# Adding the experts' rows to the output in the scatter DMA instead of on VectorE at the end

**Trace summary.** How to read it: one execution, slowest core, us unless ns; L and a number is a source line. 1 busy time by engine, 2 the same in 40 slices (tenths; PEclk the granted TensorE clock), 3 DMA queues, 4 the chain that set the end, 5 groups by cost and what they waited for, 6 DMA issues and landing times.

```text
span 323.4 us, 8407 instructions
## 1 busy us (share of the span) xinstructions
PE 236.2 (73%) x2763; PEld 209.1 (65%) x2763; DVE 211.2 (65%) x802; ACT 174.6 (54%) x380; POOL 162.1 (50%) x209
## 2 busy tenths in 40 slices
PE   3872285689999979999987210099999999999200
PEld 2761253468888767878876210099999999999100
DVE  4567677455777899998998776056566565565056
ACT  2515372488886667878777210046666666666100
POOL 0063599401111276548758777316666666676400
PEclk9965587999999999999999755589999999999855
DMA  8981000000003012102111123123333333331197
GB/s 145 397 356 24 0 10 1 2 0 2 0 2 63 13 50 68 49 19 74 56 38 60 58 67 115 43 68 101 90 90 92 93 78 83 94 83 36 34 359 255
DMA packets 25585, 26.45 MB, mean 82 GB/s; under 512 B 8001, under 2 KB 22134, under 8 KB 25160
## 3 DMA queue, kind: packets, MB, share of 16 engines
q1 hardware_dynamic: 19376, 15.86, 17.1%
q0 software_dynamic: 3680, 6.88, 6.7%
q10 hardware_dynamic: 2488, 3.18, 2.9%
HBM read 14.90 MB, written 9.63 MB: 76 GB/s over the span
## 4 chain that ended last, share of the span: by engine, by line
PE 45%; DVE 25%; issue 8%; POOL 6%; DVEq 5%; DMA 5%; ACT 4%; SPq 1%; POOLq 0%; ACTq 0%
PE ps L1003 6%; PE ps L1005 6%; PE ps L1004 6%; PE ps L1158 5%; POOL xbuf L426 5%; DVE nmax L779 4%; PE ps L1215 4%; PE ps L1214 4%; PE ps L1213 4%; DVE wall L919 3%; PE ps L1112 2%; PE ps L1022 2%; PE ps L1174 2%; DVEq L718 2%; DMA xin<-ybuf 2%
## 5 line engine op out<-in xcount | busy, mean ns | idle before, releaser
L444 POOL DMA_INDIRECT ybuf<-yb,xin x59 | 58.0, 982 | 40.5 <-issue 29.7
L970 DVE SCALAR_TENSOR_TENSOR xTl<-ps,xTh 128x512 f16<-128x512 f32 x59 | 40.8, 691 | 35.8 <-ACT xTh L599 35.7
L599 ACT ACTIVATE xTh<-ps 128x512 f16<-128x512 f32 x59 | 35.2, 597 | 44.5 <-PE ps L1005 44.5
L1158 PE MATMUL ps<-v,probT 128*128 128x128 f32 x392 | 50.7, 281 | 4.3 <-DVE h L847 4.1
L1158 PEld LDWEIGHTS ps<-v,probT 128*128 128x128 f32 x392 | 45.9, 191 | 6.9 <-DVE h L847 5.0
L1004 PE MATMUL ps<-xeT,wall 128*128 128x128 f16 x236 | 43.6, 222 | 0.0
L1003 PE MATMUL ps<-xeT,wall 128*128 128x128 f16 x236 | 43.6, 222 | 0.0
L1005 PE MATMUL ps<-xeT,wall 128*128 128x128 f16 x236 | 43.6, 222 | 0.0
L433 POOL TENSOR_TENSOR rstd<-veps,mhalf_c 128x1 f32<-128x1 f32 x28 | 15.9, 568 | 53.4 <-DVE veps L867 53.3
L1215 PE MATMUL ps<-wall,xTh 128*128 x236 | 42.6, 219 | 0.0
L1213 PE MATMUL ps<-wall,xTh 128*128 x236 | 42.6, 219 | 0.0
(11 more groups left out here) (219 smaller groups left out, 642.3 us busy)
## 6 DMA issues: line engine op xcount, KB each, us to landing
wall<-in_w SPq DMA_DIRECT2D x2, 2048.0 KB, 10.1
xin<-xbuf SPq DMA_DIRECT2D x59, 65.0 KB, 1.8
rowB<-in_w SPq DMA_DIRECT2D x1, 1792.0 KB, 16.1
ybuf<-yb,xin POOLq DMA_INDIRECT x59, 2.3
rowB<-rowA SPq DMA_DIRECT2D x4, 192.0 KB, 2.5
prob<-ybuf SPq DMA_DIRECT2D x2, 384.0 KB, 5.7
yTh<-ybuf SPq DMA_DIRECT2D x2, 384.0 KB, 7.2
probT<-ybuf ACTq DMA_DIRECT2D x2, 384.0 KB, 7.9
```

Source lines behind the costliest of these rows:

```text
L444: pool.indirect_dma_start(ybuf, bass.IndirectOffsetOnAxis(ap=xin[:, n % RING, ROW - 1:ROW].bitcast(I32), axis=0), yb[:, n % RING, :], None ...
L599: nc.scalar.activation(huh[:, n % HR, :], ps[:, n % 4, :], ACT.Relu).then_inc(huh_ready, 1)
L970: own.scalar_tensor_tensor(hul[:, n % HR, :], ps[:, n % 4, :], 0.0, huh[:, n % HR, :], ALU.max, ALU.subtract).then_inc(hul_ready, 1)
L1158: last = mm(ps[:, 6, 0:P], probT[:, u, i * P:(i + 1) * P], v32[:, b * T + i, :], start=(i == 0), stop=(i == T - 1))
```

**Starting point.**

- median of 3 runs: 325.48 us (325.34 to 329.51)
- time of the profiled execution: 325.27 us
- its span in the profile: 323.4 us
- busy: TensorE: 236.2 us (73%)
- busy: VectorE: 211.2 us (65%)
- busy: ScalarE: 174.6 us (54%)
- busy: GpSimd: 162.1 us (50%)
- 59 scatters to `ybuf` on GpSimd, busy: 58.0 us, 982 ns each
- first and last `weigh` begin at: 214.9 us and 300.9 us
- mean DMA rate over the span: 82 GB/s

**Task.**

```python
def _L0_ffn_ref(x, W_router, W1, b1, W2, b2):
    TOP_K = 2
    B, T, C = x.shape
    E = W_router.shape[1]
    x_flat = x.reshape(B * T, C)
    logits = x_flat @ W_router
    probs = jax.nn.softmax(logits, axis=-1)
    topk_p, topk_i = jax.lax.top_k(probs, TOP_K)
    topk_p = topk_p / topk_p.sum(axis=-1, keepdims=True)
    combine = (jax.nn.one_hot(topk_i, E, dtype=x_flat.dtype) * topk_p[..., None]).sum(axis=1)
    out = jnp.zeros_like(x_flat)
    for e in range(E):
        h = jax.nn.relu(x_flat @ W1[e] + b1[e])
        y = h @ W2[e] + b2[e]
        out = out + combine[:, e:e + 1] * y
    return out.reshape(B, T, C)
...
h = _L0_tok_ref(x, L0_tok_W, L0_tok_b, L0_tok_effective_scale)
h = h + _L0_attn_ref(_layernorm(h, axis=-1), ...)
h = h + _L0_ffn_ref(_layernorm(h, axis=-1), ...)
return h
```

**Change tried.**

`ybuf`, its loads and the sums are gone, and with them `results`. The output tensor gets 1024 more rows, which take the padding and are cut off on the host. SyncE stores `h` of each of the 4 rows to the output as its last tile has been normalised, while attention and routing go on for the others, and once all output rows are written, `give_back` scatters each step's rows into the output with `compute_op=ALU.add`. The row number that a token carries is now that of its output row.

Both rows of one token may not be added at the same time. Within one expert all rows are different, so scatters of one expert may overlap; for each step, a new table `tab_wait` holds 16 times the number of steps before its expert, plus 16. SyncE waits (`allow`) until `landed` has that count and then counts up `permit`, for which `give_back` waits. The leftover steps form a ninth group with rows of their own. `allow` of step n - 8 stands ahead of `load_rows` of step n on SyncE. The results `yb` now have a place of their own for every step (in `v32`, the old ring, and `h`), so a load waits for the `weigh` of 12 steps earlier instead of a landed scatter. VectorE copies the row numbers of each step out of `xin` (`row_no`). One scatter of zeros to padding rows goes ahead of the first.

```diff
+LAG = 8
+SPARE = NS - 2 * B * N // S
+OUT_ROWS = B * N + S + SPARE * S
...
+        def yb(n):
+
+            return v32[:, n, :] if n < NT else yb_sb[:, n - NT, :] if n < NT + RING else h[:, n - NT - RING, :]
...
-        def results(eng, side):
-
-            for r in range(RING):
-                eng.wait_ge(yb_free[r], 16 * len(range(r, NS, RING)))
-            y = ybuf.rearrange("(b n k) d -> b n (k d)", b=B, k=2)
-            mine = [i for i in range(len(PIECES)) if i % 2 == side]
-            if side:
-                eng.dma_start(y_last, y[:, N - LAST:N, :].rearrange("b p d -> p b d")).then_inc(yin_ready[-1], 16)
-            for i in mine:
-                b, t = PIECES[i]
-                eng.dma_start(yin[b].rearrange("p i k d -> p i (k d)")[:, t:t + 3, :],
-                              y[b, 0:N - LAST, :].rearrange("(p i) d -> p i d", i=T - 1)[:, t:t + 3, :])\
-                    .then_inc(yin_ready[i], 16)
-            if not side:
-                eng.wait_ge(last_ready, 1)
-                eng.dma_start(out[:, N - LAST:N, :].rearrange("b p d -> p b d"), h_last).then_inc(st_out, 16)
-            for i in mine:
-                b, t = PIECES[i]
-                eng.wait_ge(sum_ready, i + 1)
-                eng.dma_start(out[b, 0:N - LAST, :].rearrange("(p i) d -> p i d", i=T - 1)[:, t:t + 3, :],
-                              h[:, b * T + t:b * T + t + 3, :]).then_inc(st_out, 16)
-            eng.wait_ge(st_out, 16 * (len(PIECES) + 1))
+        def out_rows(b):
+
+            return out[b * N:b * N + N - LAST, :].rearrange("(p i) d -> p i d", i=T - 1)
...
             for g, (a, z) in enumerate(GROUPS):
                 sp.wait_ge(x2l_ready, z)
                 sp.dma_start(rowB[:, a:z, 0:P], rowA[:, a:z, 0:P]).then_inc(dup_ready[g], 16)
+                if z % T == 0:
+                    b = z // T - 1
+                    sp.wait_ge(o_used, z)
+                    sp.dma_start(out_rows(b), h[:, b * T:z - 1, :]).then_inc(out_ready, 16)
+            sp.dma_start(out[0:B * N, :].rearrange("(b n) d -> n b d", b=B)[N - LAST:N, :, :],
+                         h[:].rearrange("p (b t) d -> p b t d", b=B)[0:LAST, :, T - 1, :]).then_inc(out_ready, 16)
...
             def load_rows(n):
 
-                row = sp.value_load(tab_row[0:1, n:n + 1], min_val=0, max_val=DUMMY)
+                row = sp.value_load(tab_row[0:1, n:n + 1], min_val=0, max_val=DUMMY + (SPARE - 1) * S)
                 if n >= RING:
-                    sp.wait_ge(yb_free[n % RING], 16 * (n // RING))
+                    sp.wait_ge(y_ready, n - RING + 1)
...
+            def allow(n):
+
+                earlier = sp.value_load(tab_wait[0:1, n:n + 1], min_val=BASE, max_val=BASE + 16 * NS)
+                sp.wait_ge(landed, earlier)
+                sp.sem_inc(permit, 1)
+
             sp.wait_ge(table_ready, 1)
-            for n in range(NS):
-                load_rows(n)
-
-
-            results(sp, 0)
+            for n in range(NS + LAG):
+                if n >= LAG:
+                    allow(n - LAG)
+                if n < NS:
+                    load_rows(n)
+            sp.wait_ge(landed, BASE + 16 * NS)
+            sp.wait_ge(out_ready, 16 * N_OUT)
...
+            def add_rows(row_nos, y):
+
+                pool.indirect_dma_start(out, bass.IndirectOffsetOnAxis(ap=row_nos, axis=0), y, None,
+                                        bounds_check=OUT_ROWS - 1, oob_is_err=True, compute_op=ALU.add)\
+                    .then_inc(landed, 16)
+
             def give_back(n):
 
                 pool.wait_ge(y_ready, n + 1)
-                pool.indirect_dma_start(
-                    ybuf, bass.IndirectOffsetOnAxis(ap=xin[:, n % RING, ROW - 1:ROW].bitcast(I32), axis=0),
-                    yb[:, n % RING, :], None,
-                    bounds_check=2 * B * N - 1, oob_is_err=False).then_inc(yb_free[n % RING], 16)
+                pool.wait_ge(permit, n + 1)
+                add_rows(row_no[:, n:n + 1], yb(n))
+
+            pool.wait_ge(out_ready, 16 * N_OUT)
+            add_rows(pad_row[:, ROW - 1:ROW].bitcast(I32), pad_row[:, 0:P])
...
+            own.tensor_scalar(tab_wait[:], sj[:], 16.0, float(BASE), ALU.mult, ALU.add)
...
                 own.tensor_copy(xeT[:, n % HR, :], ps[:, 4 + n % 2, 0:S].bitcast(F16)).then_inc(xe_ready, 1)
+                own.tensor_copy(row_no[:, n:n + 1], xin[:, n % RING, ROW - 1:ROW].bitcast(I32))
...
-            dve.wait_ge(yin_ready[-1], 16)
-            for k in range(2):
-                own.tensor_tensor(h_last, h_last, y_last.rearrange("p b (k d) -> p b k d", k=2)[:, :, k, :], ALU.add)
-                done = dve.drain()
-            done.then_inc(last_ready, 1)
-            for i, (b, t) in enumerate(PIECES):
-                dve.wait_ge(yin_ready[i], 16)
-                hb = h[:, b * T + t:b * T + t + 3, :]
-                own.tensor_tensor(hb, hb, yin[b][:, t:t + 3, 0, :], ALU.add)
-                dve.drain()
-                own.tensor_tensor(hb, hb, yin[b][:, t:t + 3, 1, :], ALU.add).then_inc(sum_ready, 1)
```

More of the change, by code:

```diff
@@ L46 @@
 PACK = 8
-NOWHERE = 16384
 WC = 512
@@ L164, in build @@
         packf, tab_pack = sb("packf", [P, NW]), sb("tab_pack", [P, NW], I32)
-        tab_row = sb("tab_row", [P, NSP], I32)
+        tab_row, tab_wait = sb("tab_row", [P, NSP], I32), sb("tab_wait", [P, NSP], I32)
         tab_pad = sb("tab_pad", [P, E], I32)
@@ L170, in build @@
         xeT = sb("xeT", [P, HR, 2 * S], F16)
-        yb = sb("yb", [P, RING, P])
+        yb_sb = sb("yb", [P, RING, P])
+        row_no = sb("row_no", [P, NS], I32)
         w10_sb = [rowB[:].rearrange("p t c -> p (t c)")[:, k * WC:(k + 1) * WC] for k in range(E - 1)]
@@ L177, in build @@
         hul = xTl[:, 0:HR * HC * S].rearrange("p (u c) -> p u c", u=HR)
[L178 to L185, removed]
+        def yb(n):
+            return v32[:, n, :] if n < NT else yb_sb[:, n - NT, :] if n < NT + RING else h[:, n - NT - RING, :]
+        xbuf = nc.dram_tensor("xbuf", [DUMMY + SPARE * S, ROW], F32, kind="Internal").ap()
         mx_dram = nc.dram_tensor("mx_dram", [P * 5], F32, kind="Internal").ap()
-        ybuf = nc.dram_tensor("ybuf", [2 * B * N, P], F32, kind="Internal").ap()
-        (ld_tab, ld_wb, ld_filt, ld_small, ld_w1, ld_w10, ld_w2, st_out) = map(sem, (
-            "ld_tab", "ld_wb", "ld_filt", "ld_small", "ld_w1", "ld_w10", "ld_w2", "st_out"))
+        (ld_tab, ld_wb, ld_filt, ld_small, ld_w1, ld_w10, ld_w2) = map(sem, (
+            "ld_tab", "ld_wb", "ld_filt", "ld_small", "ld_w1", "ld_w10", "ld_w2"))
         ld_seg = [sem(f"ld_seg{b}") for b in range(B)]
@@ L220, in build @@
             "xe_mm", "xe_ready", "h_mm", "huh_ready", "hul_ready", "e_mm", "y_ready"))
[L221 to L225, removed]
+        landed, permit, out_ready = sem("landed"), sem("permit"), sem("out_ready")
+        N_OUT = B + 3
+        BASE = 16
         C_G, C_V, C_R, C_1, C_2 = range(5)
@@ L245, in z_bank @@
             return 6 if b == 1 else 2
+        spare = xin[:, 0:SPARE, :]
         def store_pad(eng, row0):
             eng.dma_start(xbuf[row0, :], pad_row[:]).then_inc(pads_stored, 16)
-        def results(eng, side):
-            for r in range(RING):
-                eng.wait_ge(yb_free[r], 16 * len(range(r, NS, RING)))
-            y = ybuf.rearrange("(b n k) d -> b n (k d)", b=B, k=2)
-            mine = [i for i in range(len(PIECES)) if i % 2 == side]
-            if side:
-                eng.dma_start(y_last, y[:, N - LAST:N, :].rearrange("b p d -> p b d")).then_inc(yin_ready[-1], 16)
-            for i in mine:
-                b, t = PIECES[i]
-                eng.dma_start(yin[b].rearrange("p i k d -> p i (k d)")[:, t:t + 3, :],
-                              y[b, 0:N - LAST, :].rearrange("(p i) d -> p i d", i=T - 1)[:, t:t + 3, :])\
-                    .then_inc(yin_ready[i], 16)
-            if not side:
-                eng.wait_ge(last_ready, 1)
-                eng.dma_start(out[:, N - LAST:N, :].rearrange("b p d -> p b d"), h_last).then_inc(st_out, 16)
-            for i in mine:
-                b, t = PIECES[i]
-                eng.wait_ge(sum_ready, i + 1)
-                eng.dma_start(out[b, 0:N - LAST, :].rearrange("(p i) d -> p i d", i=T - 1)[:, t:t + 3, :],
-                              h[:, b * T + t:b * T + t + 3, :]).then_inc(st_out, 16)
-            eng.wait_ge(st_out, 16 * (len(PIECES) + 1))
+        def out_rows(b):
+            return out[b * N:b * N + N - LAST, :].rearrange("(p i) d -> p i d", i=T - 1)
         block = ctx.enter_context(nc.Block())
@@ L307, in _ @@
             sp.wait_ge(pad_const, 1)
-            store_pad(sp, slice(DUMMY, DUMMY + S))
+            sp.dma_start(xbuf[DUMMY:DUMMY + SPARE * S, :].rearrange("(j p) c -> p j c", p=P), spare).then_inc(pads_stored, 16)
+            sp.dma_start(out[B * N:B * N + S, :], pad_row[:, 0:P]).then_inc(out_ready, 16)
+            sp.dma_start(out[B * N + S:OUT_ROWS, :].rearrange("(j p) c -> p j c", p=P), spare[:, :, 0:P])\
```

(25 more changed lines are left out.)

**Forecast.** It took TensorE to pace the expert steps, with a chain of its own at the end: 325.5 - 18.2 (end removed) + 3 (fences left over) + 1 (longer last landing) = 311.3 us; predicted 311 us, between 307 and 322 us.

**Outcome.** Slower: a run takes 8.7% more time than it did.

The change makes the kernel slower: 355.73 us (median of 4, 354.66 to 357.55) against 327.5 us (median of 4, 325.34 to 329.66), a ratio of 1.087 with a 95% interval of 1.076 to 1.098. The median of the kernel before stood at 325.48 us while it had three runs (325.34, 325.48 and 329.51 us); a fourth of 329.66 us moved it. The profiled execution took 356.3 us, and its span is 354.4 us against 323.4 us before.

The account below looks back on a forecast made before the run.

Parts of the forecast that it names:

- GpSimd has about 0.22 us of slack in a step: Expert steps: GpSimd can scatter every 1.29 us behind TensorE's 1.51, so 59 steps give back up to 13 us.
- 3 us for the steps: Expert steps: of 16 us for eight fences, up to 13 us is given back, so about 3 us remain.
- The rival in the prediction: Expert steps: adding costs GpSimd 60% more, 1.87 us a step, near 338 us; slower by over 2% had chance 0.08.
- The chance given to slower: Whole kernel: a chance of 0.08 that the change makes it slower by over 2%.
- 0.3 us for the hop over SyncE at a fence: Change of expert: after the last scatter lands, the hop over SyncE to the next scatter takes an estimated 0.3 us.
- About 2 us a fence, eight fences: Changes of expert: waiting for an adding scatter's landing, estimated at 3 us, costs 2 us a fence, 16 us for eight.
- The change takes 18.2 us off the path: Kernel end: loads, sums and stores after the last landing at 305.2 us go from the 323.4 us span, saving 18.2 us.
- The stores of h, moved into attention: Attention: the DMA engines have room there for the stores of h, so nothing is counted for them.

**Why the prediction was wrong.**

**The main cause.** The forecast was 311 us, and 355.73 us was measured. GpSimd's row of 59 scatters became the longest chain of the kernel and grew by 40.7 us, from 87.04 to 127.75 us, while removing the final loads and sums shortened the end by 11.3 us only. Two things make the row long. An adding scatter occupies GpSimd for 1.56 us instead of 0.98 us, and with 0.30 us between two that is 1.87 us a step, where TensorE needs 1.51 us: 21.9 us of the 40.7. And at the eight changes of expert, where GpSimd must wait until all scatters of earlier experts have landed (a fence), the next scatter starts about 4.2 us after the last: 18.8 us more than eight paces. With the fences left out the span came down by 18.2 us (354.4 to 336.2), with plain scatters instead of adding ones by 12.9 us (to 341.5). The latter is less than 21.9 us because plain scatters do not fall back to 1.51 us here: a third cost, below, holds most of them at 1.72 us.

**"GpSimd has about 0.22 us of slack in a step", the step that failed.** The prediction took the 1.29 us that a plain scatter needs back to back as the pace of the adding one as well, and let 59 steps give back up to 13 us of fence waits. So it counted 3 us for the steps, where the row of scatters and its later start took 42.3 us. Adding turned slack into a deficit of 0.36 us a step. The rival in the prediction had this mechanism (60% more work, 1.87 us a step, about 338 us). Its pace was right; its total was 18 us short, since it counted 1 us a fence where 2.3 us over the pace were measured, and let the last landing end the kernel. The chance given to slower, 0.08, was much too small. The rows of before held no duration of an adding scatter, and nothing supported taking it as equal to a plain one. The change also moves a scatter's 65 KB in other pieces: over the whole kernel the software queue moved 10,432 packets for 7.40 MB, and with plain scatters in place of adding ones 3,712 for the same 7.40 MB, so adding costs 112 more packets in each of 60 scatters. Whether the packets are what makes GpSimd's part longer was not tested.

**The same step, once more: slack is no use if the permission comes late.** Even with plain scatters the fence waits were not made up: with fences and without adding, the kernel took 343.73 us, and GpSimd went at 1.72 us a step with finished results waiting. In the changed kernel each scatter needs a permit, a count that SyncE raises after a look at a table. This adds a second register read to SyncE's round (0.27 us, 0.15 us of arithmetic, and gaps), and without fences the round took 1.66 us, above TensorE's 1.51 us. With neither adding nor fences the time was 324.93 us, only 0.7% below the 327.04 us of the kernel before, and its span 323.8 us. With the permits left out as well the span was 313.5 us, and the pace 1.51 us. The prediction counted 0.3 us for the hop over SyncE at a fence, and nothing for SyncE's work in the other steps. Of these 10.3 us, 1.5 us lie ahead of the steps, since the first load was issued that much later in this execution, before any permit. The other 8.8 us (8.1 us by the medians of the times) are GpSimd waiting for permits, and not for results that came late: after the first step every result was ready 1.3 to 4.2 us before its scatter began, against 0.8 us in most steps without permits. Adding scatters take 1.87 us, more than SyncE's 1.66 us, so the permits probably cost less under them; adding without permits was not run.

**"About 2 us a fence, eight fences".** This was nearly right in size and wrong in what became of it. At the first fence the chain of waits has 3.34 us from start to landing (the prediction estimated 3), and the hop from the landing at 232.17 us to the next scatter at 233.04 us is 0.87 us (it estimated 0.3). Eight gaps are 18.8 us over the pace of 1.87 us, against 16 forecast; over the 1.29 us from which the prediction counted they are 23.5 us. They were all paid, instead of 13 us of them being given back.

The Trainium skill, on the page "DMA: Bandwidth & Descriptors" under "Anatomy of one DMA", fits a DMA issued from GpSimd at about 2.0 us plus the bytes over 436,000 per us; for 65 KB my estimate by it is 2.15 us. The plain scatters of the kernel before agree (median 2.3 us from issue to landing), but the adding ones take 3.4 us, so here the measurement decides. The same page of the Trainium skill, under "Rules for kernel authors", wants an accumulating DMA's semaphore awaited before another access of the same bytes, which is what the fences do; no run here shows what happens without that.

**"The change takes 18.2 us off the path".** This read the chain of waits of the old kernel and assumed that the last landing would end the new one. GpSimd's closing DRAIN, the instruction with which it ends its part of the program, had been hidden behind the loads and sums: it ended at 313.5 us of 323.4 us. In the kernel with neither adding, fences nor permits, all scatters had landed and SyncE was through at 305.0 us, but the DRAIN held the end until 313.2 us of a span of 313.5 us. So 9.9 us of span (9.6 us by the medians) was all that the removal brought there.

**What held.** The stores of h, moved into attention, cost nothing that shows: the first load of the steps is issued 0.5 us later in the changed kernel than before, and 0.4 us earlier in the kernel without adding, fences and permits, which has the same stores. The loads and sums did leave the path. One might think that loads held back behind the fences starve TensorE and so set the end. The trace refutes it: after the first step every result was ready at least 1.79 us before its scatter began, and 12.3 us before at the end. Moving the fences three steps later among SyncE's loads gave no gain (360.82 us).

**What to carry to other kernels.**

Before work moves to another engine's instruction, price that instruction's new form against the pace of the stage: here 0.36 us too much a step, times 59 (21 us), was more than the 18.2 us that the prediction hoped to save, and nearly twice the 11.3 us by which the end got shorter. Per-step permission from a third engine puts that engine's round into the same comparison, so count its register reads too. And when the last stage of a kernel is removed, look for what else ends late but was hidden behind it, such as the closing DRAIN of an engine that now works last.

**What the runs showed of the hardware.**

- A scatter of 128 rows of 512 bytes kept GpSimd busy for 0.98 us as a plain write and 1.56 us with `compute_op=ALU.add`, with 0.30 us between two back to back in both. It landed 2.3 us after issue as a write (median, kernel before) and 3.4 us when adding.
- Adding scatters moved 144 packets each in the window that was compared (from 240 to 244.4 us: 288 for 0.13 MB, two scatters' bytes), plain ones 32 (64 for two), for the same bytes.
- GpSimd's closing DRAIN ended 10.5 us after the start of the last scatter with plain scatters (303.05 to 313.5 us; 302.74 to 313.2 us) and 8.8 us after it with adding ones (345.36 to 354.2 us; 327.17 us to 312.5 + 23.5 = 336.0 us). What it does in the 5.5 us (adding) or 8.2 us (plain) after SyncE has seen the last landing stays open.
- A register read from SBUF on SyncE took 0.27 us, and 0.15 us more for its arithmetic; with the DMA issue of 0.33 us and the gaps between, a round of two reads and one DMA took 1.66 us.
